# Seven low-ranked experts of a mixture of experts joined into three units, one core

**Profile.** How to read it: one execution, slowest core, us unless ns; L and a number is a source line. 1 busy time by engine, 2 the same in 40 slices (tenths; PEclk the granted TensorE clock), 3 DMA queues, 4 the chain that set the end, 5 groups by cost and what they waited for, 6 DMA issues and landing times.

```text
span 537.0 us, 11374 instructions
## 1 busy us (share of the span) xinstructions
PE 481.8 (90%) x3913; PEld 417.9 (78%) x3914; DVE 218.6 (41%) x727; ACT 231.1 (43%) x554; POOL 140.7 (26%) x260
## 2 busy tenths in 40 slices
PE   1999996998999998789999999999998999999930
PEld 1988894777877887666677999888898999999920
DVE  3534525788877878620111111112121222222217
ACT  2644634675666664122222333333443444444414
POOL 0000101365766776710102221221221111111110
PEclk9999999999999999779999999999999999999985
DMA  8833594000000000179434566576779999989328
GB/s 233 269 118 118 205 381 177 2 14 20 31 25 22 30 31 25 53 214 274 134 119 155 174 208 206 165 245 184 226 224 266 276 268 276 280 258 291 108 96 278
DMA packets 66475, 89.66 MB, mean 167 GB/s; under 512 B 21750, under 2 KB 35936, under 8 KB 66422
## 3 DMA queue, kind: packets, MB, share of 16 engines
q1 hardware_dynamic: 61652, 80.23, 50.0%
q0 software_dynamic: 3792, 7.42, 4.1%
q10 hardware_dynamic: 978, 1.33, 0.9%
HBM read 70.41 MB, written 18.55 MB: 166 GB/s over the span
## 4 chain that ended last, share of the span: by engine, by line
PE 65%; DMA 6%; issue 4%; DVE 4%; POOL 3%; SPq 1%; ACT 0%; POOLq 0%; DVEq 0%; ACTq 0%
PE PS L1171 26%; PE PS L1161 13%; PE PS L1180 4%; PE PS L787 4%; PE PS L962 3%; PE PS L1190 3%; DMA arena<-slots 2%; DMA results<-arena 2%; PE PS L1150 2%; PE PS L978 2%; PE PS L790 2%; PE PS L898 2%; PE PS L917 1%; PE PS L931 1%; POOL slots L531 1%
## 5 line engine op out<-in xcount | busy, mean ns | idle before, releaser
L1171 PE MATMUL PS<-arena,W 128*128 128x128 f32 (+12 forms) x1024 | 163.6, 308 | 0.0
L1171 PEld LDWEIGHTS PS<-arena,W 128*128 128x128 f32 x1024 | 140.1, 191 | 17.3 <-issue 9.6
L770 ACT ACTIVATE arena<-PS,b12s 128x128 f32<-128x128 f32 (+12 forms) x128 | 50.9, 398 | 151.2 <-PE PS L1171 151.2
L583 POOL DMA_INDIRECT results<-arena x48 | 45.9, 957 | 241.7 <-DVE arena L1652 145.0
L1161 PE MATMUL PS<-arena,W 96*128 96x128 f32 (+12 forms) x512 | 77.7, 305 | 0.0
L1161 PEld LDWEIGHTS PS<-arena,W 96*128 96x128 f32 x512 | 69.8, 191 | 4.6
L765 ACT ACTIVATE arena<-PS,b12s 128x128 f32<-128x128 f32 (+12 forms) x128 | 50.9, 398 | 27.5 <-PE PS L1161 20.2
L1643 DVE COPY arena<-PS 64x128 f32<-64x128 f32 (+12 forms) x32 | 10.6, 331 | 112.6 <-PE PS L1180 112.6
L833 PE MATMUL PS<-tokwT,arena 128*128 128x192 f32 x256 | 44.3, 327 | 0.9 <-issue 0.5
L833 PEld LDWEIGHTS PS<-tokwT,arena 128*128 128x128 f32 x256 | 41.2, 190 | 1.4 <-issue 0.8
L1652 DVE COPY arena<-PS 128x192 f32<-128x192 f32 (+1 forms) x32 | 14.0, 439 | 67.1 <-PE PS L1190 67.1
(11 more groups left out here) (258 smaller groups left out, 691.0 us busy)
## 6 DMA issues: line engine op xcount, KB each, us to landing
W<-in_L_ffn_W_dram SPq DMA_DIRECT2D x32, 1024.0 KB, 8.4
W<-in_L_ffn_W_dram SPq DMA_DIRECT2D x32, 384.0 KB, 5.4
slots<-pad SPq DMA_DIRECT2D x1, 9312.0 KB, 29.6
arena<-in_x_dram SPq DMA_DIRECT2D x16, 512.0 KB, 4.4
W<-in_L_ffn_W_dram SPq DMA_DIRECT2D x32, 128.0 KB
W<-results SPq DMA_DIRECT2D x3, 768.0 KB, 6.1
arena<-slots SPq DMA_DIRECT2D x10, 194.0 KB, 2.5
arena<-slots SPq DMA_DIRECT2D x19, 97.0 KB, 5.9
```

What stands on the lines that cost most here:

```text
L583: pool.indirect_dma_start(out=results, out_offset=bass.IndirectOffsetOnAxis(ap=xs[k % 4][0:rows, c, D:D + 1].bitcast(u32), axis=0), in_=yb ...
L770: act.activation(h2b[:, m, 0:W], PS[:, L2_BANKS[m], 0:W], ACT.Gelu, bias=b12s[:, 4 + m, k:k + 1]).then_inc(sem("g2"), 1)
L1171: ins = pe.matmul(PS[:, L2_BANKS[m], 0:W], W2[slot][:, q, m * P:(m + 1) * P], h1b[:, q, 0:W], start=(q == 0), stop=(q == 3))
```

**Starting point.**

| what | before |
|---|---|
| time, median of 3 runs | 539.23 us |
| the profiled execution: its own time | 538.81 us |
| the profiled execution: its span | 537.0 us |
| PE busy in the span | 481.8 us (90%) |
| ACT, DVE, POOL busy | 231.1, 218.6, 140.7 us |
| L1171 (layer 2), PE busy | 163.6 us, 1024 records |
| L1161 (layer 1), PE busy | 77.7 us, 512 records |
| DMA moved | 89.66 MB |
| first and last layer 4 matmul begin | 263.9 us, 515.7 us |

**Reference program.**

```python
scores = jax.nn.softmax(xt @ gate_w.T, axis=-1)            # 32 experts
topk_w, topk_idx = jax.lax.top_k(scores, 2)
topk_w = topk_w / (topk_w.sum(-1, keepdims=True) + 1e-20)
h = gelu(jnp.einsum('nd,edh->enh', xt, W1) + b1[:, None, :])   # 192 -> 512
h = gelu(jnp.einsum('enh,ehg->eng', h, W2) + b2[:, None, :])   # 512 -> 512
z = jnp.einsum('eng,egb->enb', h, W3) + b3[:, None, :]         # 512 -> 64
out_all = jnp.einsum('enb,ebo->eno', z, Wl) + bl[:, None, :]   # 64 -> 192
sel = jnp.take_along_axis(out_all.transpose(1, 0, 2), topk_idx[:, :, None], axis=1)
y = (sel * topk_w[:, :, None]).sum(axis=1)
```

**Change tried.** The seven experts of ranks 25 to 31 get widths of 64 (four of them) and 32 (three) in place of 128, and are not computed on their own but in three joint units: the three of width 32 behind position 3, two of width 64 behind position 7, two behind position 11. In a joint unit the tokens of all members share one set of up to 128 rows. Layers 1 and 2 are turned round: the tokens are the stationary operand (64 or 32 columns of the array each), the expert's weights the moving operand with 512 columns, and each member writes its own partitions of one PSUM bank. The result is biased by VectorE with bias rows loaded from DRAM, passes through the Gelu on ScalarE, and is transposed back in four blocks. Layers 3 and 4 keep the weights' side and are done member by member. The steps of a unit are laid between the matmuls of positions k and k+1. The ring gets a fifth slot, laid over buffers of the embedding and the attention, and is indexed by the order of loading. Rows of positions 4 to 15 are requested ahead of the wait for the slot, joint rows and bias rows ahead of the unit's weights. W3, WL and bl now count on the semaphore of W2.

```diff
-WIDTHS = (344, 328, 304, 256, 216, 216, 192, 184, 176, 168, 160, 144, 136) + (P,) * 19
+WIDTHS = (344, 328, 304, 256, 216, 216, 192, 184, 176, 168, 160, 144, 136) + (P,) * 12 + (64,) * 4 + (32,) * 3
...
-RING = 4
+RING = 5
+SPARE_SLOT = 3
+
+
+SINGLES = 25
+JOINT = (((29, 0, 32), (30, 32, 32), (31, 64, 32)), ((25, 0, 64), (26, 64, 64)), ((27, 0, 64), (28, 64, 64)))
+JOINT_AT = (3, 7, 11)
+ROWS_FIRST = range(4, 16)
+
+
+UNITS = []
+for _k in range(SINGLES):
+    UNITS.append((_k,))
+    if _k in JOINT_AT:
+        UNITS.append(tuple(m[0] for m in JOINT[JOINT_AT.index(_k)]))
+ORDER = [k for u in UNITS for k in u]
+TURN = {k: i for i, k in enumerate(ORDER)}
+UNIT = {k: i for i, u in enumerate(UNITS) for k in u}
+JOINED = [m[0] for g in JOINT for m in g]
+LINKS = 15
...
+        W1 = [sb(f"W1_{i}", [HALF, 2, HID]) for i in range(RING - 1)]
+        W1.append(early[0:HALF, 0:2 * HID].rearrange("p (c n) -> p c n", c=2))
+        W2 = [sb(f"W2_{i}", [P, 4, HID]) for i in range(RING - 1)]
+        W2.append(early[:, 2 * HID:6 * HID].rearrange("p (c n) -> p c n", c=4))
+
+        blocks = [W2[SPARE_SLOT][:, 2 * i:2 * i + 2, :].rearrange("p a (j n) -> p (a j) n", j=4) for i in range(2)]
+        W3 = [sb(f"W3_{i}", [P, 4, BOT]) for i in range(RING - 1)]
+        W3.append(early[:, 6 * HID:6 * HID + 4 * BOT].rearrange("p (c n) -> p c n", c=4))
+        WL = [sb(f"WL_{i}", [P, D]) for i in range(RING - 1)]
+        WL.append(early[:, 6 * HID + 4 * BOT:6 * HID + 4 * BOT + D])
+
+
+        b1p, b2p = probs[0][:, 0:HID], probs[1][:, 0:HID]
+        hj = pT[0][:, 0:4, :].rearrange("p c n -> p (c n)")
+        hjT = pT[1][:, 0:4, :]
+        xjT = qT[0]
+        zj = xT[0][:, 0, :]
+        xj = row[0]
...
+            def load_joined(g):
+
+                need(sp, "joint_sent", 16 * sum(len(JOINT[i]) for i in range(g)))
+                for m, (k, at, rows) in enumerate(JOINT[g]):
+                    one = bass.ds(sp.value_load(expert_i[0:1, k:k + 1], min_val=0, max_val=EXPERTS - 1), 1)
+                    sp.dma_start(xj[m][0:rows, :], slots[bass.ds(place_in_slots(k), rows), :]).then_inc(sem("joint_in"), 16)
+                    sp.dma_start(b1p[at:at + rows, :], b1[one, :].broadcast_to([rows, HID])).then_inc(sem("joint_in"), 16)
+                    sp.dma_start(b2p[at:at + rows, :], b2[one, :].broadcast_to([rows, HID])).then_inc(sem("joint_in"), 16)
+
+            def load_rows(k):
+                chunks = len(parts(k))
+                base = place_in_slots(k)
+                if k >= 4:
+                    sp.wait_ge(sem(f"sent{k % 4}"), sent(k - 4))
+                sp.dma_start(xs[k % 4][:, 0:chunks, :], slots[bass.ds(base, chunks * P), :].rearrange("(c p) d -> p c d", p=P)).then_inc(sem(f"xs_in{k % 4}"), 16)
+
+            def load_expert(i):
+
+                k = ORDER[i]
+                slot = i % RING
                 e = sp.value_load(expert_i[0:1, k:k + 1], min_val=0, max_val=EXPERTS - 1)
-                base = sp.value_load(base_i[0:1, k:k + 1], min_val=0, max_val=(EXPERTS - 1) * CAP)
-                slot, n = k % RING, len(parts(k))
-                if k >= RING:
-                    sp.wait_ge(sem("l4"), k - RING + 1)
+                if k in ROWS_FIRST:
+                    load_rows(k)
+                if i >= RING:
+                    sp.wait_ge(sem("l4"), i - RING + 1)
                 load_first(slot, e, sem(f"w1_in{slot}"))
-                if k == 0:
-                    for i in range(NT - 4, NT):
-                        scattered(sp, i, i)
-                if k >= 4:
-                    load_rest(slot, e, sem(f"w2_in{slot}"), sem(f"w3_in{slot}"))
-                    sp.wait_ge(sem(f"sent{k % 4}"), sent(k - 4))
-                sp.dma_start(xs[k % 4][:, 0:n, :], slots[bass.ds(base, n * P), :].rearrange("(c p) d -> p c d", p=P)).then_inc(sem(f"xs_in{k % 4}"), 16)
-                if k < 4:
-                    load_rest(slot, e, sem(f"w2_in{slot}"), sem(f"w3_in{slot}"))
+                if i == 0:
+                    for n in range(NT - 4, NT):
+                        scattered(sp, n, n)
+                if i < 4:
+                    load_rows(k)
+                load_rest(slot, e, sem(f"w2_in{slot}"))
+                if 4 <= k < SINGLES and k not in ROWS_FIRST:
+                    load_rows(k)
+                for g in range(len(JOINT)):
+                    if i + 1 == TURN[JOINT[g][0][0]]:
+                        load_joined(g)
...
+            def joint_gelu(g, n):
+                act.wait_ge(sem("joint"), link(g, n - 1))
+                rows = joint_rows(g)
+                act.activation(hj[0:rows, :], hj[0:rows, :], ACT.Gelu).then_inc(sem("joint"), 1)
+
+            for k in range(SINGLES):
                 W = WIDTHS[k]
+                g = joint_at(k)
                 for m in range(4):
                     act.wait_ge(sem("l1"), 4 * k + m + 1)
                     act.activation(h1b[:, m, 0:W], PS[:, L1_BANKS[m], 0:W], ACT.Gelu, bias=b12s[:, m, k:k + 1]).then_inc(sem("g1"), 1)
@@ -768,9 +867,13 @@
                     if m == 0 and k:
                         act.wait_ge(sem("l3"), k)
                     act.activation(h2b[:, m, 0:W], PS[:, L2_BANKS[m], 0:W], ACT.Gelu, bias=b12s[:, 4 + m, k:k + 1]).then_inc(sem("g2"), 1)
-
-
-            act.wait_ge(sem("g_w"), 6)
+                    if m == 1 and g is not None:
+                        joint_gelu(g, 5)
+                if g is not None:
+                    joint_gelu(g, 10)
...
+            def joint_turn_rows(g, k):
+
+                pe.wait_ge(sem("g1"), 4 * k + 2)
+                pe.wait_ge(sem("joint_in"), joint_in(g))
+                for m, (pos, at, rows) in enumerate(JOINT[g]):
+                    for q in range(2):
+                        ins = pe.transpose(PS[0:HALF, 2, q * P + at:q * P + at + rows], xj[m][0:rows, q * HALF:(q + 1) * HALF],
+                                           ident[0:rows, 0:rows])
+                ins.then_inc(sem("joint"), 1)
+
+            def joint_layer1(g):
+                for pos, at, rows in JOINT[g]:
+                    i = TURN[pos]
+                    pe.wait_ge(sem(f"w1_in{i % RING}"), 16 * (i // RING) + 16)
+                pe.wait_ge(sem("joint"), link(g, 2))
+                for q in range(2):
+                    for pos, at, rows in JOINT[g]:
+                        ins = pe.matmul(PS[at:at + rows, 1, :], xjT[:, q, at:at + rows], W1[TURN[pos] % RING][:, q, :],
+                                        start=(q == 0), stop=(q == 1), skip_group_check=True)
+                ins.then_inc(sem("joint"), 1)
+
+            def joint_turn(g, bank, n):
+
+                pe.wait_ge(sem("joint"), link(g, n - 1))
+                rows = joint_rows(g)
+                for c in range(4):
+                    ins = pe.transpose(PS[:, bank, c * P:c * P + rows], hj[0:rows, c * P:(c + 1) * P], ident[0:rows, 0:rows])
+                ins.then_inc(sem("joint"), 1)
+
+            def joint_layer2(g, k):
+
+                for pos, at, rows in JOINT[g]:
+                    i = TURN[pos]
+                    pe.wait_ge(sem(f"w2_in{i % RING}"), 64 * (i // RING) + 64)
+                pe.wait_ge(sem("g2"), 4 * k + 1)
+                pe.wait_ge(sem("joint"), link(g, 7))
+                for q in range(4):
+                    for pos, at, rows in JOINT[g]:
+                        ins = pe.matmul(PS[at:at + rows, 5, :], hjT[:, q, at:at + rows], W2[TURN[pos] % RING][:, q, :],
+                                        start=(q == 0), stop=(q == 3), skip_group_check=True)
+                ins.then_inc(sem("joint"), 1)
+
+            def joint_layer3(g, k):
+
+                pe.wait_ge(sem("joint"), link(g, 12))
+                pe.wait_ge(sem("z"), 2 * k + 2)
+                for pair in (JOINT[g][0:2], JOINT[g][2:]):
+                    for q in range(4):
+                        for pos, at, rows in pair:
+                            m = UNITS[UNIT[pos]].index(pos)
+                            half = BOT * (m % 2)
+                            ins = pe.matmul(PS[half:half + BOT, 7, m // 2 * rows:(m // 2 + 1) * rows], W3[TURN[pos] % RING][:, q, :],
+                                            hjT[:, q, at:at + rows], start=(q == 0), stop=(q == 3), skip_group_check=True)
+                ins.then_inc(sem("joint"), 1)
+
+            def joint_layer4(g):
+                pe.wait_ge(sem("joint"), link(g, 15))
+                for m, (pos, at, rows) in enumerate(JOINT[g]):
+                    half, col = BOT * (m // 2), P + m % 2 * D
+                    pe.matmul(PS[half:half + rows, 7, col:col + D], zj[0:BOT + 1, at:at + rows], WL[TURN[pos] % RING][0:BOT + 1, :],
+                              start=True, stop=True).then_inc(sem("l4"), 1)
+
             turn_rows(0)
             keep_warm(12, 3)
-            for k in range(EXPERTS):
+            for k in range(SINGLES):
+                g, f = joint_at(k), joint_at(k - 1)
                 layer1(k)
+                if joint_at(k - 2) is not None:
```

(179 more changed lines are left out.)

55 lines of the change are left out of this document (28 added, 27 removed).

**Outcome.** Change in run time: +2.3%.

The kernel after takes 550.49 us (median of 4 runs, 549.62 to 550.85), the kernel before on the same chip 538.73 us. The ratio is 1.0234, 95% interval 1.0205 to 1.0263: slower by 11.8 us where 13 us less were forecast. The profiled execution of after took 549.62 us, its span is 547.8 us. Some executions come out one or two per cent longer, whatever the kernel; the ratios here leave those out, the medians do not.

What follows compares the result with a forecast made beforehand. TensorE was taken to bound the expert stage: 46.8 us removed against 29 us added left 18 us, less 5 us for chain and late loads, 13 us faster: 526 us, 8 times in 10 between 519 and 535 us.

Steps and rivals of the forecast that it cites:

- TensorE bounds the stage: Expert stage: TensorE busy throughout both windows at clock 1.00; DMA share 0.63 in wide experts, 0.96 in narrow ones.
- seven experts of 6.68 us leave its path: Tail of the expert stage: removing seven experts of width 128, begun 6.68 us apart, takes 46.8 us off TensorE.
- Members' matmuls in different columns overlap fully: Layers 1 and 2 of each joint unit: members' matmuls run together, so a unit pays 12 x 0.42 = 5.0 us.
- The three units cost 29 us: Joint units' added TensorE work: 9.1 + 9.1 + 10.7 = 29 us, leaving a balance of 18 us.
- The short records: Transposes, layers 3 and 4: 32 records per pair, 44 in the triple, at 0.13 us: 4.1 and 5.7 us.
- 5 us off for the units' chain and late loads: Joint units: 5 us deducted for the PE, VectorE, ScalarE chain and some late weight loads; the total transfer fits.
- Late loads near position 5 and behind position 11: Expert stage: some weights arrive late at these two places; the fifth slot covers most of it.
- The fit of the transfer: Joint units' weights move forward to where DMA has a third of its time free, so the total transfer fits.
- The strongest way to be slower: Joint units: members' 512-column matmuls do not overlap, adding 20 us, about 546 us; slower by over 0.3% overall: 0.10.
- the loop path: Narrow experts: tokens exceed the narrow widths and this path runs; called a small chance, no size given.
- The forecast of 526 us: Whole kernel: 526 us, 8 times in 10 between 519 and 535 us; faster by over 0.3%: 0.86.

**Why the prediction was wrong.**

The main cause: the kernel after is slower because the results of a joint unit leave in two or three scatters, each of which waits for the one before to land; the rows and, through the order of SyncE's requests, the weights of later experts wait for them. With one scatter for each unit and the waits for it kept, the kernel took 527.35 us, 0.9872 of before, where the change took 550.49 us, 1.0234 of before: a difference of 0.0362 or 19.5 us. With only SyncE freed of its wait for those scatters, and the scatters left as they were, it took 535.76 us, 0.9955 of before: 15.0 us of the difference run through SyncE's wait. With both edits the ratio was 0.973, 524 us.

Point by point:

- *TensorE bounds the stage, and seven experts of 6.68 us leave its path, 46.8 us.* Right. The narrow experts of the kernel after still begin 6.69 us apart.
- *Members' matmuls in different columns overlap fully, 5.0 us for layers 1 and 2 of a unit.* Right. Twelve records of 512 columns of the three-member unit took 1.85 us, which is 4 x 0.43 and an edge; layer 2 took 3.6 us; together 5.4 us. The Trainium skill, "TensorE: Matmul & The Clock Gate", section "Part 3: Packing small matmuls", says that matmuls at different tile positions run at the same time, and gives 2.38 times for three column tiles. The trace agrees on the overlap; if a record alone costs the 0.43 us of a round, which no run measured, it comes to 12 x 0.43 / 1.85 = 2.8 times.
- *The three units cost 29 us.* Too much by 4.5 us. By the traces, at full clock: turning rows 0.4, 0.3 and 0.3, layer 1 1.8 each, layer 2 3.6 each, the two turns 0.8, 1.0 and 1.0, layer 3 1.0, 0.6 and 0.6, layer 4 0.8 each, so about 8.5, 8 and 8 us, 24.5 in sum. The short records were mis-sized at 0.13 us: the 24 records of 32 columns in layer 3 of the first unit took 1.04 us, 0.04 each. The gross gain was thus 46.8 - 24.5 = 22.3 us and not 18.
- *5 us off for the units' chain and late loads, since the transfer fits.* This is the step that failed. The term was 33 us: the gross gain of 22.3 us and the 10.8 us by which the span grew (547.8 against 537.0 us); 1.3 us of that lie ahead of the stage, as its first layer 1 began at 240.00 in place of 238.72 us. TensorE stood for 20.3 us: 1.75 + 6.22 us at the second unit (behind position 7), 1.61 + 7.12 us at the third (behind position 11), 3.63 us at the rows of position 16. The kernel before stood for rows once in the stage, for 1.7 us:

```profile
PE PS L1150 <- DMA arena<-slots: 1.7, 1, 1.7
```

  The other 13 us or so are slower matmuls in and behind each stand. It is a remainder, but two readings bear it out. TensorE's busy time fell by 8.8 us (481.8 to 473.0) where 22.3 were due, which leaves 13.5 us. And at the second unit alone 25.64 us passed in the kernel after and 13.97 us, 0.39 of them standing, with one scatter: 12.1 us lost, 8.0 standing and 4.1 slow.
- *Late loads near position 5 and behind position 11, mostly covered by the fifth slot.* The second place was hit, the first was not, and as much was lost behind position 7, which was not named. The fifth slot could not cover it: SyncE stood at a wait for row buffers ahead of the request for the weights, from 329 to 340 us, and not at a wait for a slot.
- *The fit of the transfer was argued by its mean.* The share was right, and beside the point: DMA ran at 139 GB/s from 330 to 344 us, while SyncE was held, and at 288 GB/s from 350 to 357 us, while TensorE stood. Room in a queue that is not being asked is worth nothing. The prediction looked at who frees a slot and not at who frees the rows' buffers: a scatter by GpSimd, 4 to 8 us from one member's to the next. In the kernel before a scatter took 5.8 us from issue to landing by the median, 2.3 to 8.3 us, and each expert's waited for those of the expert before. A narrow expert takes 6.69 us and one of 216 columns 10.9 us, so that chain had no room for two more landings behind position 3. That could be read in the trace before. Its chain of work that ended last has a scatter's landing that SyncE waited for and, behind the requests that came after it, the slow transfer of an expert's rows; TensorE's 1.7 us of standing follow:

```profile
391.29 6.94 DMA results<-arena
...
403.50 8.47 DMA arena<-slots
```

- *The strongest way to be slower: no overlap, 546 us.* The number came close to 550.49 us by luck; the mechanism did not occur. Nor did the loop path run: GpSimd issued 48 scatters of results in both kernels, as many as the fixed widths ask for.
- *The forecast of 526 us.* That the kernel with both edits came to 524 us does not confirm the sum. Without any loss the gross gain would give 516 us, so some 8 us were still lost there, and the gain that was put too low makes up for them.

What fell on the way: moving the joint rows behind the weights in SyncE's order while keeping the wait changed nothing (549.82 us), as TensorE then stood 16.1 us for the bias and token rows. The order of requests was the path of the delay, not its source. What is not settled: of the standing at the third unit, 4.6 us stayed with SyncE's wait gone, 6.3 us with one scatter and 2.7 us with both. In the first two the rows of position 11 wait for a scatter ahead of its weights, and the weights of two slots are asked for at 384 to 391 us, 4 us apart; no run separated this from the transfer's own time.

**What to carry to other kernels.**

When work is joined or moved, follow every buffer to the one who frees it, also through a third engine and DRAM, and count how many of those serial steps fall into one unit's time; a chain that already takes most of one unit's time can't take two or three links more. A queue that issues in order passes a wait for a small transfer on to all the large ones behind it: look for stretches in which DMA idles right ahead of a stretch in which it is full. And price a stand of TensorE with the slow matmuls behind it: here 4.1 us behind 8.0 us of standing at the second unit, and 4.9 us behind 3.6 us in the tail, where three experts took 28.55 us in place of 20.07.

**What the runs showed of the hardware.**

- What a scatter takes depends on what else is being moved, and hardly on its rows. The three scatters of the three-member unit in the kernel after have 32 rows (24.6 KB) each; from issue to landing they took:

```profile
323.90 6.27 DMA results<-arena,row
330.44 5.57 DMA results<-arena,row
336.28 2.05 DMA results<-arena,row
```

The core's DMA moved 287 GB/s from 324 to 330 us and 240 GB/s from 330 to 336 us, but 8 GB/s from 336 to 339 us. In the kernel before, a scatter of 128 rows issued at 439.33 us had GpSimd waiting for its landing until 446.03 us, 6.7 us, with 265 GB/s being moved.

The Trainium skill, "DMA: Bandwidth & Descriptors", section "Anatomy of one DMA — SWDGE (gpsimd) path", puts one such DMA at about 2.0 us and the bytes over 436 GB/s; an estimate from that page is 2.1 us. The trace agrees where DMA was all but idle, 2.05 us, and has 5.57 and 6.27 us where weights were in flight; there the measurement decides.

- After 6.22 us of standing the granted clock was 0.50 in the window 350 to 357 us, which is the lower of the levels 1.2 and 2.4 GHz, and 0.71 up to 366 us, the lower level for part of it. The 8 records of 512 columns took 3.68 us; in the kernel with one scatter, where the clock was 1.00, 7 of them took 1.88 us.
- Two or three column groups with the same 512 moving columns cost one round of 0.43 us, whether two or three, also where the weights are the moving operand and the tokens are the stationary one.
